# Wide attention scores: the first pass as two 64-row products in the halves of the array

### Which function is being tuned?

```python
x = x + attn(xn) + ffn(xn)          # xn = layernorm(x), (4, 1024, 128)
# attn
q, k, v = xn @ w_q, xn @ w_k, xn @ w_v        # 16 heads of 64
dot = einsum('bqhd,bkhd->bhqk', q * s, k * s) # s = 1/8, causal mask
out = einsum('bhqk,bkhd->bqhd', softmax(dot), v) @ w_u + b_u
# ffn: 8 experts, hidden 512, relu, gates of the two best experts
```

### Which lines change?

For the blocks of 768 and 1024 keys, the first pass (q_hi · k_hi) is made of two products of 64 rows. The first takes the head's own rows of `q_zd` part 0 and of `k_hi` and gives the first half of the keys; the second takes the other 64 rows and gives the second half, from a copy of q_hi where zeros stood and from the k_hi that `k_c` holds in these rows. They write two banks. The keys are cut in equal halves (384 or 512) in both passes, and the row maximum reads the two banks through a view of two pieces. The copy of q_hi for these two slots is one more DMA in each spread.

```diff
         def key_pieces(slot):
             n = 2 * P * (slot + 1)
-            return [(k0, min(512, n - k0)) for k0 in range(0, n, 512)]
+            return [(0, n)] if slot < 2 else [(0, n // 2), (n // 2, n // 2)]

         def score_view(unit):
             n = 2 * P * (slot_of(unit) + 1)
             if n > 512:
-                return ps[:, 0:2, :].rearrange("p a n -> p (a n)")[:, 0:n]
+                return ps[:, 0:2, 0:n // 2]
             return ps[:, 2, 0:n]
+
+        def by_banks(unit, v):
+            return v.rearrange("p (b n) -> p b n", b=2) if slot_of(unit) >= 2 else v
...
         def spread_done(pair, h):
-            return 64 * (pair + 1) - (16 if h == 0 else 0)
+            return 80 * (pair + 1) - (16 if h == 0 else 0)
...
                         (q_zd[h][his, 1], q_lo[mine, :].bitcast(F32)),
+                        (q_zd[h][his, 0, 2 * P:NQ], q_hi[mine, 2 * P:NQ].bitcast(F32)),
                         (k_c[h][mine], k_lo[mine, :].bitcast(F32)),
...
+                sp.dma_start(q_zd[0][his, 0, 2 * P:NQ].bitcast(F32), q_hi[mine, 2 * P:NQ].bitcast(F32)).then_inc(qk_in[0], 16)
                 sp.wait_ge(qk_lo, 2)
...
-                nc.vector.tensor_tensor_reduce(prb[slot_of(unit)][:, :], score_view(unit), mask[:, NK - n:NK], 1.0, MASKED,
+                nc.vector.tensor_tensor_reduce(by_banks(unit, prb[slot_of(unit)][:, :]), score_view(unit),
+                                               by_banks(unit, mask[:, NK - n:NK]), 1.0, MASKED,
                                                ALU.add, ALU.min, nmax[:, m]).then_inc(max_done, 1)
...
-                for part, keys in enumerate((k_hi[pair % 2], k_c[h])):
-                    for b, (k0, nk) in enumerate(key_pieces(slot)):
-                        mm = pe.matmul(ps[:, b if slot >= 2 else 2, 0:nk], q_zd[h][:, part, q], keys[:, k0:k0 + nk],
-                                       start=(part == 0), stop=(part == 1))
+                pieces = key_pieces(slot)
+                if slot < 2:
+                    pe.matmul(ps[:, 2, 0:pieces[0][1]], q_zd[h][:, 0, q], k_hi[pair % 2][:, 0:pieces[0][1]], start=True, stop=False)
+                else:
+                    mine, his = slice(HD * h, HD * (h + 1)), slice(HD * (1 - h), HD * (2 - h))
+                    for b, (rows, keys) in enumerate(((mine, k_hi[pair % 2]), (his, k_c[h]))):
+                        k0, nk = pieces[b]
+                        pe.matmul(ps[:, b, 0:nk], q_zd[h][rows, 0, q], keys[rows, k0:k0 + nk], start=True, stop=False)
+                for b, (k0, nk) in enumerate(pieces):
+                    mm = pe.matmul(ps[:, b if slot >= 2 else 2, 0:nk], q_zd[h][:, 1, q], k_c[h][:, k0:k0 + nk],
+                                   start=False, stop=True)
                 mm.then_inc(s_ready, 1)
```

### What does the profiler show before the change?

How to read it: one execution, slowest core, us unless ns; L and a number is a source line. 1 busy time by engine, 2 the same in 40 slices (tenths; PEclk the granted TensorE clock), 3 DMA queues, 4 the chain that set the end, 5 groups by cost and what they waited for, 6 DMA issues and landing times.

```text
span 247.9 us, 4140 instructions; the slowest of 8 cores (239.1 to 247.9 us)
## 1 busy us (share of the span) xinstructions
PE 220.1 (89%) x1255; PEld 188.2 (76%) x1255; DVE 193.7 (78%) x410; ACT 172.8 (70%) x361; POOL 161.8 (65%) x218
## 2 busy tenths in 40 slices
PE   6298949999979998999999989999699988998854
PEld 6177738789868896889698969887588867897843
DVE  2978897989884988697878988698739797889443
ACT  2357939777976898778975997589557894897110
POOL 3729736697679948985799769967586648345000
PEclk9779968999999999999999999999799999999795
DMA  4539074644793199418933685267721894402011
GB/s 121 113 90 189 3 148 94 167 151 115 156 256 91 42 198 245 100 56 191 247 84 94 123 244 129 82 132 193 189 66 42 189 228 86 137 21 87 0 42 42
DMA packets 18517, 30.88 MB, mean 125 GB/s; under 512 B 2524, under 2 KB 7360, under 8 KB 18496
## 3 DMA queue, kind: packets, MB, share of 16 engines
q1 hardware_dynamic: 16064, 26.40, 45.1%
q10 hardware_dynamic: 2432, 4.23, 6.2%
HBM read 14.32 MB, written 0.31 MB: 59 GB/s over the span
## 4 chain that ended last, share of the span: by engine, by line
PE 38%; DVE 17%; POOL 11%; DMA 10%; issue 10%; ACT 7%; SPq 5%; ACTq 0%; POOLq 0%; DVEq 0%
PE ps L1027 12%; DMA o<-o 5%; PE ps L1007 5%; PE ps L994 5%; PE ps L948 4%; PE ps L950 4%; PE ps L949 4%; DVE pT_lo L781 3%; SPq L346 3%; DVE prb L770 3%; DVE hid_lo L756 2%; POOL k_lo L499 2%; DMA k_c<-k_hi 2%; ACT pT_hi L621 2%; DVE xn L735 2%
## 5 line engine op out<-in xcount | busy, mean ns | idle before, releaser
L770 DVE CUSTOM_DVE_ANT_0 prb<-ps,mask 128x1024 f32<-128x1024 f32 (+1 forms) x64 | 52.3, 818 | 22.0 <-PE ps L994 19.9
L621 ACT ACTIVATE pT_hi<-ps 128x256 fp32r<-128x256 f32 (+1 forms) x96 | 47.9, 516 | 25.4 <-PE ps L1007 25.0
L610 ACT ACTIVATE prb<-prb,nmax 128x1024 f32<-128x1024 f32 (+1 forms) x64 | 53.1, 829 | 14.9 <-DVE nmax L770 13.5
L781 DVE TENSOR_TENSOR pT_lo<-ps,pT_hi 128x256 fp32r<-128x256 f32 (+1 forms) x96 | 54.3, 593 | 10.0 <-ACT pT_hi L621 9.0
L1007 PE MATMUL ps<-ident,prb 128*128 128x128 f32 x320 | 48.0, 274 | 0.4 <-DVE pT_lo L781 0.4
L1007 PEld LDWEIGHTS ps<-ident,prb 128*128 128x128 f32 x320 | 38.5, 141 | 6.7 <-issue 0.8
L1027 PE MATMUL ps<-pT_hi,vv 128*128 128x256 f32 (+2 forms) x120 | 39.3, 343 | 0.0
L1027 PE MATMUL ps<-pT_lo,vv 128*128 128x256 f32 (+2 forms) x120 | 38.1, 339 | 0.0
L756 DVE SCALAR_TENSOR_TENSOR hid_lo<-h_st,rb,hid_hi 128x512 fp32r<-128x512 f32 x32 | 30.1, 947 | 0.0
L994 PE MATMUL ps<-k_hi,q_zd 128*128 128x256 f32 (+1 forms) x96 | 29.6, 362 | 0.7 <-DVE nmax L770 0.7
L994 PE MATMUL ps<-k_c,q_zd 128*128 128x256 f32 (+1 forms) x96 | 29.3, 360 | 0.0
(11 more groups left out here) (146 smaller groups left out, 487.5 us busy)
## 6 DMA issues: line engine op xcount, KB each, us to landing
w_raw<-w SPq DMA_DIRECT2D x16, 256.0 KB, 4.7
r_bc<-recip_rows ACTq DMA_DIRECT2D x16, 256.0 KB, 3.6
q_zd<-q_hi SPq DMA_DIRECT2D x15, 256.0 KB, 3.2
k_c<-k_lo SPq DMA_DIRECT2D x15, 256.0 KB, 4.9
k_c<-k_hi SPq DMA_DIRECT2D x15, 256.0 KB, 5.2
g_bc<-gate_rows SPq DMA_DIRECT2D x9, 256.0 KB, 4.4
q_zd<-q_lo SPq DMA_DIRECT2D x16, 128.0 KB, 3.2
o<-o SPq DMA_DIRECT2D x14, 128.0 KB, 3.5
```

The lines of the kernel that those rows point to most:

```text
L610: nc.scalar.activation(v, v, ACT.Exp, bias=nmax[:, m], scale=-1.0, accum_out=rsum[:, head % 4, slot:slot + 1]).then_inc(exp_done, 1)
L621: nc.scalar.activation(pT_view(pT_hi[head % 2], unit, c), chunk_view(unit, c), ACT.Copy).then_inc(t_hi, 1)
L770: nc.vector.tensor_tensor_reduce(prb[slot_of(unit)][:, :], score_view(unit), mask[:, NK - n:NK], 1.0, MASKED, ALU.add, ALU.min, nmax[:, m] ...
L781: nc.vector.tensor_tensor(pT_view(pT_lo[head % 2], unit, c), chunk_view(unit, c), pT_view(pT_hi[head % 2], unit, c).bitcast(F32), ALU.subt ...
```

### How long did it take before?

| | |
|---|---|
| time, median of 3 (lowest to highest) | 248.95 us (246.9 to 251.68) |
| span of the profiled execution, slowest core | 247.9 us (cores 239.1 to 247.9) |
| TensorE matmul | 220.1 us busy, 89%, 1255 instructions |
| TensorE weight load | 188.2 us, 76% |
| VectorE | 193.7 us, 78% |
| ScalarE | 172.8 us, 70% |
| GpSimd | 161.8 us, 65% |
| chain that ended last | TensorE 38%, VectorE 17%, GpSimd 11%, DMA 10%, issue 10%, ScalarE 7%, SyncE queue 5% |
| score products (line 994) | 96 with k_hi: 29.6 us, 96 with k_c: 29.3 us |
| row maximum (line 770) | 64, 818 ns each; 19.9 us idle before, waiting for the scores |

### Faster or slower?

The kernel now needs 2.3% more time.

| | before | after |
|---|---|---|
| median of 5 executions (lowest to highest) | 248.5 us (246.33 to 251.68) | 254.07 us (251.46 to 259.67) |
| ratio, 95% interval | | 1.0233 (1.0168 to 1.0297) |
| profiled execution, slowest core's span | 247.9 us | 256.69 us, span 254.9 us |
| TensorE matmul busy, slowest core | 220.1 us | 228.3 us |
| the same, mean of the 8 cores | 218.2 us | 224.8 us |

The kernel is 2.3% slower (1.7 to 3.0%). The medians include executions in which the cores of one die ran longer at a lower clock, the profiled one of after among them, while the ratios and the mean spans of the experiments leave such executions out.

The account below looks back on a forecast made before the run. TensorE was taken to set the pace from 70 to 135 us, the SyncE queue and its transfers at the start and around 58 to 70 and 162 to 175 us; -3.9 + 2.5 + 1.0 = -0.4 us gave 248.5 us, range 244.5 to 254.

Parts of the forecast that it names:

- The saving by running in halves side by side: First pass of wide blocks: halves if the 64-row products run together, 0.17 plus 0.23 us per head, 6.5 us over 16 heads.
- The cost of changing the array's shape: Between half-array and full-array products: up to 0.16 us lost twice for 32 blocks, 10 us; a tenth counted, 1 us.
- Six tenths of TensorE's work on the path: Of the 6.5 us of TensorE's work saved, about six tenths taken as lying where TensorE ends last: 3.9 us.
- The added copy, +2.5 us: SyncE queue: one more DMA issue per spread, 0.62 us at two spreads at the start and two late passages, 2.5 us.
- The late stretch: SyncE queue, around 162 to 175 us: five issues ahead of the o copy keep TensorE's input waiting until 175 us.
- The rival named there: Array empties fully at both changes: 10 us against 6.5 saved, plus queue's 2.5, 255 us; slower by over 2% given 0.27.

### Why was the prediction wrong?

The forecast was 248.5 us, practically no change, with a range up to 254; the kernel took 254.07 and was 2.3% slower than before (ratio 1.0233). The main cause, as far as the runs show it, is that TensorE lost work by the change instead of saving it: each wide block took 0.18 or 0.21 us more, 6.2 us in all. In the profiles of before and after, TensorE's busy time rose from 218.2 to 224.8 us (mean of the cores; a part is a lower clock, 0.952 for 0.962), while the rest of the span stayed, 24.9 and 24.0 us. The added copy costs besides: with full-array products it raised the mean span over the cores from 241.3 to 245.1 us.

**The saving by running in halves side by side, 6.5 us of TensorE's work: right as streaming.** The two products start within 0.01 us of each other, and the pair takes 0.43 us where the same two in one half of the array took 0.66: 0.23 us is saved, as forecast.

**The cost of changing the array's shape, put at a tenth of 10 us: this step failed.** Of a 1024-key block 0.23 us of streaming was saved, and it took 1.10 us instead of 0.92: 0.41 us was paid. Of a 768-key block 0.17 was saved, and it took 0.92 instead of 0.71: 0.38 was paid. Over 16 heads that is 12.6 us paid for 6.4 saved: 6.2 us more of TensorE's work, where 6.5 less was forecast against 1.0 for the change of shape. The trace showed what goes with it: around the change no weights are loaded ahead, though otherwise each load lies under the product before it. With both 64-row products in the same half the same 0.4 us was paid (1.32 us per block), and with three pairs in a row it was paid once per block and not per pair (0.36 us in all), so it belongs to the change of shape and not to the pair. The estimate had weighed only the tail of a matmul, 0.16 us at each change, and then taken a tenth of it with no row to support the tenth; even the whole of it, 0.32 us per block, is less than what was paid.

**Six tenths of TensorE's work on the path, -3.9 us: the term had nothing to act on, and its weight was not shown.** With the shape changes kept, the copy left out and both products in the same half, TensorE's blocks cost 0.4 us more each than before. Yet the mean span over the cores was 243.5 us, in a single execution, 2.2 us above the 241.3 us of the kernel that has only the new cut of the keys. TensorE's wait ahead of the output projection was 2.9 us there, not 7.2, and its mean clock 0.980, not 0.969. Work laid into waits came back in part as fewer waits and a higher clock.

**The added copy, +2.5 us: right in kind and somewhat small.** With full-array products and the copy alone the mean span rose from 241.3 to 245.1 us, and with a second copy to 251.0. The way it was priced was wrong: at the start nothing was lost, since the last copy of k_hi landed at 25.5 us after and 25.8 before. An issue put the o copy (the head's output, copied to the other half of the partitions) off by 0.29 to 0.54 us rather than 0.62, but at six passages of each core, of which two were counted. The late stretch was also misread: seven issues stand ahead of the o copy there, from 162.81 to 168.71 us, and not five. The rest came otherwise: TensorE's wait ahead of the output projection rose by 1.7 us with one copy and by 4.9 with two, and its matmuls' busy time by 2.2 and 3.5 us (means over the cores) though they were the same matmuls, as more of them ran at the lower clock: the mean went from 0.969 to 0.958 and 0.955.

**The rival named there, that the array empties in full at both changes, 255 us:** it has the time nearly right, in part by luck. As a sum it was two terms, 3.5 us net for the shape, where TensorE's work grew by 6.2, and 2.5 for the queue, where the copy alone measured 3.8. The runs show both kinds, and the two sizes together are above what the kernel lost.

How the parts add up: the copy alone gave a ratio of 1.0174 (0.9951 to 1.0396), the pairs alone 1.0177 (0.9943 to 1.0411), both together 1.0233 (1.0168 to 1.0297), and neither, with only the new cut, 0.9885 (0.9689 to 1.0081). What is shown is that TensorE's blocks got longer, and that time rises with the number of copies: with two, and the same full-array products, the ratio was 1.0338 (1.014 to 1.0536). That the longer blocks alone cost time is not clear of the noise, and the 243.5 us of the kernel with both products in one half warns against it. The split of the 2.3% between the two is not shown: their intervals are wide and they do not simply add. In the kernel after, TensorE's wait ahead of the output projection was 7.1 us, against 7.5 in before, so that there the copy does not show as a wait. That one takes up time in which TensorE waits for the other is a reading of the waits that was not tested by itself, nor was a kernel with the copy on another queue tried.

### What carries over to other kernels?

Before packing 64-row products, count the changes between full-array and half-array products: each wide block here paid 0.4 us for going in and out, so a single pair of 512-column products, which saves 0.23 us, could not pay. Three pairs in a row paid about as much once (0.36 us), so that a long run of pairs might gain, which no run here shows. Price an extra operand copy by a kernel that has the copy alone; where the queue that issues it also feeds another wait, one small DMA per head can cost as much as the products were to save (3.8 us here, against 3.9 hoped for). And where busy time of an engine changes, look at its waits and its clock in the same run before turning it into time.

### What did the runs show of the hardware?

- Two 64-row products in different halves of the array, into different banks, start within 0.01 us of each other and stream together: at full clock their pass takes 0.43 us, and 0.66 with both in the same half, 0.23 us for twice 512 columns instead of 0.46.
- Between full-array and half-array products the weight loads are not pulled ahead; 0.38 to 0.41 us was lost in and out, for 512 columns seen as 0.10 us ahead of the first half-array product, 0.20 in it and 0.11 in the full-array pass behind.
- The same matmuls had 2.2 us more busy time with one added copy and 3.5 with two (means over the cores), while the mean granted clock was 0.969 without, 0.958 with one and 0.955 with two. At the lower of its two levels (1.2 GHz) a product of 512 columns took 0.43 us, at the higher (2.4 GHz) 0.23.
